# First expert block gathered by engine copies, b2 added ahead of the slot table, POOL's weight split moved behind DVE's tables

## Chip, cores and metric

The kernel runs on one core of a Trainium2 chip. The metric is the device time of one execution in microseconds, the median of several runs. One further execution is recorded by the hardware profiler; its trace is what the rows below are read from. Engines are called PE (TensorE, matmul), DVE (VectorE), ACT (ScalarE), POOL (GpSimd) and SP (SyncE, which here issues DMAs). PEld is TensorE's weight load. A name with a q (ACTq) is the instruction sequencer of an engine, which runs ahead of the engine's own work.

## What is computed

A block of a transformer on x of 128 batches x 64 positions x 128 features: layer norm, cross attention with 16 heads of 8 features against a context, a residual, then a second layer norm and a mixture of experts that routes whole batches.

```python
x = x + xattn(layernorm(x), ctx, ctx, Wq, Wk, Wv, Wo)
x = x + ffn(layernorm(x))

# ffn: b=128 batches, s=64, d=128, F=512, E=8 experts, two of them per batch
rw = softmax(x.mean(axis=1) @ Wr + br)            # one routing row per batch
tk_w, tk_i = top_k(repeat(rw, s), 2)
tk_w = softmax(tk_w)
h = gelu(einsum('nd,edf->enf', x_flat, W1) + b1)
expert_out = einsum('enf,efd->end', h, W2) + b2
out = einsum('ne,end->nd', cw, expert_out)         # cw: the two weights per token
y = out + x
return (y - mean(y)) / sqrt(var(y) + 1e-5) * gamma + beta
```

## The kernel before

**Stages.** Attention fills the span up to about 362 us, the routing and the hand-over to the experts lie between about 363 and 398 us, the experts run until shortly before the end, and a third layer norm closes. All of the change lies in the hand-over. Each engine has one program of its own, written out by hand, and they meet only in semaphores (`wait_ge`, `then_inc`). So the order of the lines of an engine is the order of its work, and an instruction that waits holds everything behind it on that engine.

**Routing.** After attention YT holds the normed, transposed activations z, and Z2 (`z_hi_lo`) holds them split into two parts that the matmuls take, 64 positions per batch. DVE works out the two experts of every batch in short dependent steps (L835 to L854), TensorE sums them over batches (L454 to L459), and DVE builds one-hot tables of 128 x 368 (L869 to L875). A slot is one batch in one expert's queue; eight slots make a block, which is the unit of expert work (512 tokens). From the tables TensorE makes the slot table (L461, L462), which DVE writes as integers (`slot_batch_int`, L878, semaphore v_r at 6), and the slot weights (L468, copied by DVE at L882). `block_starts_int` (L865, semaphore v_st) tells where each expert's blocks begin. Every engine loads these integers into registers, as bounds of its loops and as addresses (L222, `load_values`).

**b2.** TensorE computes the b2 term of every batch (L459) into a PSUM bank, ACT copies it to SBUF as B2C (L659), and it is added to YT for all 128 batches. DVE adds batches 0 to 63 in eight instructions of 128x512 that read the term from PSUM (L923), ACT adds 64 to 95 in 32 instructions of 128x64 (L656), and POOL adds 96 to 127 in four of 128x512 (L1131). DVE waits for all of them before it combines the first expert's output.

**The first block.** Its eight batches are gathered from Z2 into XG (`gathered`): three by DMAs that ACT issues (L669), two by DMAs of SP (L287), three by copies of POOL (L1121). The second block takes five DMAs of SP (L244) and three copies of POOL. ACT does 12 of its 32 adds ahead of the slot table and 20 behind its DMAs; then a nop (L672) gives a_g its first value, on which TensorE's first expert matmul waits as well as on the gather. DVE makes its slot weights, the first expert's b1 (L918), the centring matrix and its adds, and loads its bounds last.

**First weights.** ACT casts the weights of expert 0 to their high part (L639, L640); POOL subtracts for the low part (L1114, L1115) as soon as these are there, which is in the middle of DVE's routing steps. SP then loads expert 2's weights into the freed buffer ahead of everything else it waits for.

**Steady loop.** For each block and each of four hidden parts TensorE runs three matmuls of the first layer of the next block (L484 to L486) and three of the second layer of this one (L497 to L499). ACT makes gelu and its high part (L683, L687), DVE the low parts of three of the four (L893) and the combine, POOL the fourth low part (L1138), the copies of the block after next and, in the first blocks, x + beta (L1058).

TensorE has two groups of four matmuls whose result nobody reads (L464, L470, called fillers below), one behind the slot table's matmuls and one behind the slot weights'.

Of the kernel before, what the change touches and what calls it, by code (L numbers as in the profile page):

```python
# [34 lines left out]
GB = 8  # L35
# [3 lines left out]
SPG = 5  # L39
VB2, AB2 = 8, 12  # L40
ACG = 3
NOBATCH = NB
# [19 lines left out]
def build(nc, x, ctxT, wq, wk, wv, wo, w1, b1, w2, b2, wr, br, gamma, beta, out):  # L62
    es = ExitStack()
    with es:
# [136 lines left out]

        d_xg, g_xg, d_x0 = sem("d_gathered"), sem("g_gathered"), sem("d_gathered_first")
        a_whi, g_w0, v_w, v_b1 = (sem("a_weights_hi"), sem("g_weights_0_split"), sem("v_weights_split"),
# [32 lines left out]
        def _(sp):  # L236
# [40 lines left out]

            sp.wait_ge(g_w0, 2)
            load_expert(w1[2], w2[2], 0)
            sp.wait_ge(v_st, 1)  # L280
# [3 lines left out]
            sp.wait_ge(g_const, 6)  # L284
            b = slot_batches(mybir.EngineType.SP, 0, ACG, SPG - ACG)
            for k in range(ACG, SPG):
                sp.dma_start(XG[:, 0, k, :, :].bitcast(F32),  # L287
                             Z2[:, bass.ds(b[k - ACG], 1), :, :].bitcast(F32)).then_inc(d_x0, 16)
            gather(1, slot_batches(mybir.EngineType.SP, 1, 0, SPG))
            for e in range(E):  # L290
                with sp.Fori(bounds[e], bounds[e + 1]) as g:
                    b = slot_batches(mybir.EngineType.SP, g + 2, 0, SPG)
                    sp.wait_ge(d_xg, 16 * SPG * (g + 1))
                    sp.nop().then_inc(s_go, 1)
                    sp.wait_ge(p_h, FC * (g + 1))
# [21 lines left out]
        def _(pe):  # L317
# [150 lines left out]
            nc.tensor.matmul(J1[:, 0:SLOTS], ones[:, :], OH[:, 1, :], start=True, stop=True).then_inc(p_r, 1)  # L468
            for n in range(4):
                nc.tensor.matmul(bank[3][:, 0:128], ident[:, :], ones[:, :], start=True, stop=True)  # L470


            def first_layer(n, parity, par, c):

                if c == 0:
                    if isinstance(n, int):
                        pe.wait_ge(d_x0, 16 * SPG)
                    else:
                        pe.wait_ge(d_xg, 16 * SPG * n)
                    pe.wait_ge(g_xg, (GB - SPG) * (n + 1))  # L480
                pe.wait_ge(a_g, FC * n + (c + 1))
                cols, ps = slice(128 * c, 128 * c + 128), bank[c][:, :]
                hi, lo = (XG[:, bass.ds(parity, 1), :, j, :].rearrange("p o b q -> p (o b) q") for j in range(2))
                nc.tensor.matmul(ps, W1H[:, par, cols], hi, start=True, stop=False)  # L484
                nc.tensor.matmul(ps, W1L[:, par, cols], hi, start=False, stop=False)  # L485
                nc.tensor.matmul(ps, W1H[:, par, cols], lo, start=False, stop=True).then_inc(p_h, 1)  # L486
# [46 lines left out]
        def _(act):  # L533
# [124 lines left out]
            act.wait_ge(p_b2, 1)  # L658
            nc.scalar.activation(B2C[:, :], B2Y[:, :], ACT.Copy).then_inc(a_b2, 1)  # L659
            act.wait_ge(v_st, 1)  # L660
            bounds = expert_bounds(mybir.EngineType.Activation)
            act.wait_ge(a_b2, 1)
            add_b2(range(8 * VB2, 8 * VB2 + 12))
            act.wait_ge(v_r, 6)
# [3 lines left out]
            for k in range(ACG):  # L668
                act.dma_start(XG[:, 0, k, :, :].bitcast(F32),  # L669
                              Z2[:, bass.ds(b[k], 1), :, :].bitcast(F32)).then_inc(d_x0, 16)  # L670
            add_b2(range(8 * VB2 + 12, 8 * AB2))
            act.nop().then_inc(a_g, FC)  # L672
            act.wait_ge(v_b1, 1)
# [38 lines left out]
        def _(dve):  # L712
# [155 lines left out]
            for n, onehot in enumerate((PICK1, PICK2)):  # L868
# [6 lines left out]
            nc.vector.scalar_tensor_tensor(OH[:, 1, :], OH[:, 1, :], RV[:, 12:13], CW[:, :],  # L875
                                           ALU.mult, ALU.add).then_inc(v_r, 1)
            dve.wait_ge(p_r, 4)
            nc.vector.scalar_tensor_tensor(IDX[:, :], J0[0:1, 0:SLOTS], float(NOBATCH), iota_f[0:1, :],  # L878
                                           ALU.add, ALU.add).then_inc(v_r, 1)
            dve.wait_ge(v_r, 6)  # L880
            dve.wait_ge(p_r, 5)
# [32 lines left out]

            dve.nop().then_inc(v_gl, 3)
            dve.nop().then_inc(v_c, 2 * GB)
            dve.nop().then_inc(v_w, 1)
            nc.vector.tensor_copy(B1E[:, 0, :], B1A[:, 0, :]).then_inc(v_b1, 1)  # L918
            nc.vector.tensor_scalar(CEN[:, :], ident[:, :], -1.0 / D, None, ALU.add).then_inc(v_cen, 1)
            dve.wait_ge(a_b2, 1)  # L920
            for n in range(VB2):
                yt = YT[:, 512 * n:512 * n + 512].rearrange("p (b q) -> p b q", q=S)
                nc.vector.tensor_tensor(yt, yt, B2Y[:, 8 * n:8 * n + 8].unsqueeze(2).to_broadcast([128, 8, S]),  # L923
                                        ALU.add).then_inc(v_b2, 1)
            dve.wait_ge(v_r, 7)
            dve.wait_ge(g_const, 6)
            dve.wait_ge(v_st, 1)
            bounds = expert_bounds(mybir.EngineType.DVE)
            for e in range(E):
                split_gelu(bounds[e])  # L930
                if e == 0:
                    dve.wait_ge(v_b2, VB2)
                    dve.wait_ge(a_b2y, 8 * (AB2 - VB2))
                    dve.wait_ge(g_b2, NB // 8 - AB2)
                if e > 0:
                    combine(bounds[e] - 1)
                if e + 1 < E:
                    split_lo(e + 1, (e + 1) % 2)
                with dve.Fori(bounds[e] + 1, bounds[e + 1]) as g:
                    split_gelu(g)  # L940
                    combine(g - 1)
# [35 lines left out]
        def _(pool):  # L977
# [134 lines left out]

            pool.wait_ge(a_whi, 2)
            nc.gpsimd.tensor_tensor(W1L[:, 0, :], W1R[:, 0, :], W1H[:, 0, :], ALU.subtract).then_inc(g_w0, 1)  # L1114
            nc.gpsimd.tensor_tensor(W2L[:, 0, :], W2R[:, 0, :], W2H[:, 0, :], ALU.subtract).then_inc(g_w0, 1)  # L1115
            pool.nop().then_inc(g_gl, 1)

            def gather(g, b):

                for k in range(SPG, GB):  # L1120
                    nc.gpsimd.tensor_copy(XG[:, bass.ds(g & 1, 1), k, :, :],  # L1121
                                          Z2[:, bass.ds(b[k - SPG], 1), :, :].bitcast(F32)).then_inc(g_xg, 1)

            pool.wait_ge(v_r, 6)
            gather(0, slot_batches(mybir.EngineType.Pool, 0, SPG, GB - SPG))
            gather(1, slot_batches(mybir.EngineType.Pool, 1, SPG, GB - SPG))
            blocks = pool.value_load(STI[0:1, E:E + 1], min_val=2 * NB // GB, max_val=MAXBLK)
            pool.wait_ge(a_b2, 1)
            for n in range(AB2, NB // 8):
                yt = YT[:, 512 * n:512 * n + 512].rearrange("p (b q) -> p b q", q=S)  # L1130
# [59 lines left out]
```

## Time and profile before

| | us |
|---|---|
| median of 3 runs | 625.79 |
| lowest, highest | 624.58, 625.92 |
| the profiled execution, whole | 625.34 |
| its span, first to last instruction | 623.6 |
| busy: PE, DVE, ACT, POOL | 550.3, 521.8, 485.9, 464.7 |
| mean granted clock of TensorE | 0.976 |

Busy time is summed over an engine's instructions within the span. The granted clock is a share of the full speed. The page also has a chain of waits: followed back from the last instruction, at each step to what released it. Times of rows are microseconds from the start of the span.

### The profile page before, as it was taken

What the parts mean: (1) busy time and instruction counts of PE and PEld (TensorE: products, weight loads), DVE (VectorE), ACT (ScalarE), POOL (GpSimd) and SP (SyncE); (2) the same over time, 40 slices, a digit from 0 to 9 for tenths busy, and PEclk for the clock granted to TensorE, in tenths of its full rate; (3) what the DMA queues carried; (4) which work ended last, traced back from release to release, by engine and by line L of the source; (5) the groups of instructions that cost most, each with busy time, mean ns of one, the idle gap of its engine ahead of it and who ended that gap; (6) DMA issues with size and microseconds to landing.
All of it is one profiled execution on the core that took longest, in us unless ns stands there. A gap on an engine that the chain in (4) does not pass through costs nothing.

```text
span 623.6 us, 18950 instructions
## 1 busy us (share of the span) xinstructions
PE 550.3 (88%) x4481; PEld 385.7 (62%) x4481; DVE 521.8 (84%) x1473; ACT 485.9 (78%) x1124; POOL 464.7 (75%) x815
## 2 busy tenths in 40 slices
PE   3899999999999999999999716999999999999782
PEld 2455655556556556555565514788888788888662
DVE  2889898898989898989989756888888888898676
ACT  3677888888787878888887725988888888898494
POOL 5788999999999999999999754755555655554355
PEclk9999999999999999999999967999999999999998
DMA  3010100010010101000020002123322332222135
GB/s 103 27 35 11 35 25 20 22 32 27 8 34 25 34 8 34 25 24 18 17 76 2 2 1 75 56 59 89 98 63 63 89 93 59 85 73 64 44 101 169
DMA packets 55585, 30.03 MB, mean 48 GB/s; under 512 B 4857, under 2 KB 54529, under 8 KB 55553
## 3 DMA queue, kind: packets, MB, share of 16 engines
q1 hardware_dynamic: 55120, 29.47, 16.0%
q8 instruction: 12, 0.20, 0.1%
q10 hardware_dynamic: 432, 0.20, 0.1%
q14 instruction: 21, 0.16, 0.1%
HBM read 13.00 MB, written 4.19 MB: 28 GB/s over the span
## 4 chain that ended last, share of the span: by engine, by line
PE 56%; ACT 14%; DVE 12%; issue 11%; POOL 2%; DVEq 2%; ACTq 2%; DMA 0%; POOLq 0%
PE bank_pair L365 6%; PE scores_banks L354 6%; ACT v_blocks L540 5%; PE scores_banks L484 5%; PE bank_pair L497 5%; PE scores_banks L486 5%; PE scores_banks L485 5%; PE bank_pair L499 5%; PE bank_pair L498 5%; PE bank_pair L378 4%; ACT probs L591 3%; PE bank L328 2%; ACT xn L564 2%; DVE gelu L953 2%; PE bank L390 2%
## 5 line engine op out<-in xcount | busy, mean ns | idle before, releaser
L1072 POOL TENSOR_TENSOR probs<-probs,row_sum_recip 128x512 f32<-128x512 f32 x128 | 133.7, 1045 | 14.7 <-DVE row_sum_recip L792 12.5
L591 ACT ACTIVATE probs<-scores_shifted 128x512 f32<-128x512 f32 x128 | 80.8, 631 | 51.3 <-DVE scores_shifted L786 49.9
L683 ACT ACTIVATE gelu<-scores_banks,b_expert 128x512 f32<-128x512 f32 x144 | 98.5, 690 | 26.3 <-PE scores_banks L486 19.5
L1121 POOL CAST gathered<-z_hi_lo (+1 forms) x114 | 45.9, 438 | 88.7 <-PE scores_banks L486 78.6
L779 DVE TENSOR_REDUCE row_sum<-probs 128x8 f32<-128x512 f32 x128 | 87.1, 680 | 28.7 <-ACT probs L591 28.7
L776 DVE TENSOR_REDUCE row_max<-scores_banks 128x8 f32<-128x512 f32 x128 | 86.9, 679 | 9.1 <-PE scores_banks L354 8.4
L354 PE MATMUL scores_banks<-k_by_head,qT 32*64 32x256 f32 x1024 | 85.0, 401 | 10.3 <-POOL k_by_head L1040 10.2
L902 DVE SCALAR_TENSOR_TENSOR zT_then_yT<-bank_pair,slot_weight,zT_then_yT x288 | 74.7, 282 | 16.9 <-issue 15.5
L786 DVE TENSOR_TENSOR scores_shifted<-scores_banks,row_max 128x512 f32<-128x512 f32 x128 | 86.6, 677 | 0.0
L600 ACT ACTIVATE probsT<-bank_pair 128x512 f32<-128x512 f32 x128 | 76.0, 594 | 13.4 <-PE bank_pair L365 12.6
L365 PE MATMUL bank_pair<-ident,probs 128*128 128x128 f32 x512 | 83.9, 286 | 0.3 <-POOL probs L1072 0.2
L1040 POOL TENSOR_TENSOR k_by_head<-xnT_and_kT,mask_j 128x256 f32<-128x256 f32 x128 | 75.9, 616 | 4.3 <-ACT xnT_and_kT L550 4.3
L893 DVE TENSOR_TENSOR gelu_lo<-gelu,gelu_hi 128x512 fp32r<-128x512 f32 x108 | 71.5, 697 | 5.3 <-ACT gelu_hi L687 2.3
L687 ACT ACTIVATE gelu_hi<-scores_banks,b_expert 128x512 fp32r<-128x512 f32 x108 | 74.6, 691 | 0.0
L365 PEld LDWEIGHTS bank_pair<-ident,probs 128*128 128x128 f32 x512 | 53.5, 140 | 26.0 <-issue 24.4
L378 PE MATMUL bank_pair<-probsT,v_blocks 128*32 128x128 f32 x1024 | 54.5, 284 | 6.7 <-ACT attnT L611 3.8
L484 PE MATMUL scores_banks<-gathered,w_hi 128*128 (+1 forms) x144 | 56.7, 394 | 2.7 <-ACTq L672 2.0
L497 PE MATMUL bank_pair<-gelu_hi,w_hi 128*128 128x512 f32 x144 | 56.5, 392 | 1.2 <-DVE gelu_lo L893 1.1
L486 PE MATMUL scores_banks<-gathered,w_hi 128*128 (+1 forms) x144 | 56.1, 389 | 0.0
L498 PE MATMUL bank_pair<-gelu_hi,w_lo 128*128 128x512 f32 x144 | 56.1, 389 | 0.0
L499 PE MATMUL bank_pair<-gelu_lo,w_hi 128*128 128x512 f32 x144 | 56.0, 389 | 0.0
L485 PE MATMUL scores_banks<-gathered,w_lo 128*128 (+1 forms) x144 | 56.0, 389 | 0.0
(168 smaller groups left out, 1162.6 us busy)
## 6 DMA issues: line engine op xcount, KB each, us to landing
gathered<-z_hi_lo SPq DMA_DIRECT2D x187, 64.0 KB, 1.8
x_res<-in_x SPq DMA_DIRECT2D x16, 256.0 KB, 2.7
ctxT_pair<-in_ctxT SPq DMA_DIRECT2D x32, 128.0 KB, 2.0
w_raw<-in_w SPq DMA_DIRECT2D x16, 256.0 KB, 3.1
out<-gelu SPq DMA_DIRECT2D x16, 256.0 KB, 2.3
gathered<-z_hi_lo ACTq DMA_DIRECT2D x3, 64.0 KB, 1.9
wq<-in_wq SPq DMA_DIRECT2D x1, 64.0 KB, 2.4
wk<-in_wk SPq DMA_DIRECT2D x1, 64.0 KB, 2.3
```

The lines of the kernel that those rows point to most:

```text
L354: mm = nc.tensor.matmul(ps[64 * (r % 2):64 * (r % 2) + 64, r // 2, :], QT[rows, par, s, :], KM[rows, par, s, :, :].rearrange("p a k -> p ( ...
L365: mm = nc.tensor.transpose(T_ps[:, 128 * b:128 * b + 128], PP[:, k % 4, 128 * b:128 * b + 128], ident[:, :])
L484: nc.tensor.matmul(ps, W1H[:, par, cols], hi, start=True, stop=False)
L485: nc.tensor.matmul(ps, W1L[:, par, cols], hi, start=False, stop=False)
L486: nc.tensor.matmul(ps, W1H[:, par, cols], lo, start=False, stop=True).then_inc(p_h, 1)
L497: nc.tensor.matmul(ps, W2H[:, par, cols], GH[:, c, :], start=(c == 0), stop=False)
L498: nc.tensor.matmul(ps, W2L[:, par, cols], GH[:, c, :], start=False, stop=False)
L499: nc.tensor.matmul(ps, W2H[:, par, cols], GL[:, c, :], start=False, stop=(c == FC - 1)).then_inc(p_l2, 1)
L591: nc.scalar.activation(PP[:, (u - 1) % 4, :], SS[:, (u - 1) % 2, :], ACT.Exp, scale=SCALE).then_inc(a_exp, 1)
L683: nc.scalar.activation(G[:, c, :], bank[c][:, :], ACT.Gelu, bias=b1e).then_inc(a_g if c == 0 else a_gp, 1)
L779: nc.vector.reduce_sum(SM[:, k % 2, :], PP[:, k % 4, :].rearrange("p (n k) -> p n k", k=S), AX.X).then_inc(v_sum, 1)
L1072: nc.gpsimd.tensor_tensor(pp, pp, RC[:, k % 2, :].unsqueeze(2).to_broadcast([128, 8, S]), ALU.mult).then_inc(g_norm, 1)
```

## The change

Five things are done. POOL's split of expert 0's weights waits for DVE's tables (v_r at 5) and stands ahead of POOL's gather. The first block is gathered without DMAs: ACT copies its slots 0 to 3 and POOL 4 to 7, each with a semaphore of its own (a_x0, g_x0); the nop that gives TensorE a_g stands behind ACT's adds and ahead of its register loads. The b2 adds are dealt anew: DVE takes 9 instructions, three between its tables and the slot table and six right behind the slot table; ACT takes 24 batches, all ahead of its register loads; POOL keeps its four. SP gathers the second block first and loads expert 2's weights behind it. TensorE's second group of fillers is dropped. The constants and the order on DVE follow.

```diff
-VB2, AB2 = 8, 12
-ACG = 3
+V1B2, V2B2, A1B2 = 3, 9, 12
+ACG = 4
@@ SP
-            sp.wait_ge(g_w0, 2)
-            load_expert(w1[2], w2[2], 0)
             sp.wait_ge(v_st, 1)
             bounds = expert_bounds(mybir.EngineType.SP)
             sp.wait_ge(v_r, 6)
             sp.wait_ge(g_zl, NP)
             sp.wait_ge(g_const, 6)
-            b = slot_batches(mybir.EngineType.SP, 0, ACG, SPG - ACG)
-            for k in range(ACG, SPG):
-                sp.dma_start(XG[:, 0, k, :, :].bitcast(F32),
-                             Z2[:, bass.ds(b[k - ACG], 1), :, :].bitcast(F32)).then_inc(d_x0, 16)
             gather(1, slot_batches(mybir.EngineType.SP, 1, 0, SPG))
+            sp.wait_ge(g_w0, 2)
+            load_expert(w1[2], w2[2], 0)
@@ PE
             nc.tensor.matmul(J1[:, 0:SLOTS], ones[:, :], OH[:, 1, :], start=True, stop=True).then_inc(p_r, 1)
-            for n in range(4):
-                nc.tensor.matmul(bank[3][:, 0:128], ident[:, :], ones[:, :], start=True, stop=True)
...
                     if isinstance(n, int):
-                        pe.wait_ge(d_x0, 16 * SPG)
+                        pe.wait_ge(a_x0, ACG)
+                        pe.wait_ge(g_x0, GB - ACG)
                     else:
                         pe.wait_ge(d_xg, 16 * SPG * n)
-                    pe.wait_ge(g_xg, (GB - SPG) * (n + 1))
+                        pe.wait_ge(g_xg, (GB - SPG) * n)
@@ ACT
+            act.wait_ge(a_b2, 1)
+            add_b2(range(8 * V2B2, 8 * A1B2))
+            act.nop().then_inc(a_g, FC)
             act.wait_ge(v_st, 1)
             bounds = expert_bounds(mybir.EngineType.Activation)
-            act.wait_ge(a_b2, 1)
-            add_b2(range(8 * VB2, 8 * VB2 + 12))
             act.wait_ge(v_r, 6)
...
             for k in range(ACG):
-                act.dma_start(XG[:, 0, k, :, :].bitcast(F32),
-                              Z2[:, bass.ds(b[k], 1), :, :].bitcast(F32)).then_inc(d_x0, 16)
-            add_b2(range(8 * VB2 + 12, 8 * AB2))
-            act.nop().then_inc(a_g, FC)
+                nc.scalar.activation(XG[:, 0, k, :, :], Z2[:, bass.ds(b[k], 1), :, :].rearrange("p o j q -> p (o j) q")
+                                     .bitcast(F32), ACT.Copy).then_inc(a_x0, 1)
@@ DVE
+            nc.vector.tensor_copy(B1E[:, 0, :], B1A[:, 0, :]).then_inc(v_b1, 1)
...
+            dve.wait_ge(a_b2, 1)
+            add_b2(0, V1B2)
             dve.wait_ge(p_r, 4)
             nc.vector.scalar_tensor_tensor(IDX[:, :], J0[0:1, 0:SLOTS], float(NOBATCH), iota_f[0:1, :],
                                            ALU.add, ALU.add).then_inc(v_r, 1)
+            add_b2(V1B2, V2B2)
+            bounds = expert_bounds(mybir.EngineType.DVE)
             dve.wait_ge(v_r, 6)
             dve.wait_ge(p_r, 5)
             nc.vector.tensor_copy(CW[:, :], J1[:, 0:SLOTS]).then_inc(v_r, 1)
...
-            nc.vector.tensor_copy(B1E[:, 0, :], B1A[:, 0, :]).then_inc(v_b1, 1)
             nc.vector.tensor_scalar(CEN[:, :], ident[:, :], -1.0 / D, None, ALU.add).then_inc(v_cen, 1)
-            dve.wait_ge(a_b2, 1)
-            for n in range(VB2):
...
-            dve.wait_ge(v_st, 1)
-            bounds = expert_bounds(mybir.EngineType.DVE)
@@ POOL
-            pool.wait_ge(a_whi, 2)
-            nc.gpsimd.tensor_tensor(W1L[:, 0, :], W1R[:, 0, :], W1H[:, 0, :], ALU.subtract).then_inc(g_w0, 1)
-            nc.gpsimd.tensor_tensor(W2L[:, 0, :], W2R[:, 0, :], W2H[:, 0, :], ALU.subtract).then_inc(g_w0, 1)
...
+            pool.wait_ge(a_whi, 2)
+            pool.wait_ge(v_r, 5)
+            nc.gpsimd.tensor_tensor(W1L[:, 0, :], W1R[:, 0, :], W1H[:, 0, :], ALU.subtract).then_inc(g_w0, 1)
+            nc.gpsimd.tensor_tensor(W2L[:, 0, :], W2R[:, 0, :], W2H[:, 0, :], ALU.subtract).then_inc(g_w0, 1)
             pool.wait_ge(v_r, 6)
-            gather(0, slot_batches(mybir.EngineType.Pool, 0, SPG, GB - SPG))
+            b0 = slot_batches(mybir.EngineType.Pool, 0, ACG, GB - ACG)
+            for k in range(ACG, GB):
+                nc.gpsimd.tensor_copy(XG[:, 0, k, :, :], Z2[:, bass.ds(b0[k - ACG], 1), :, :].bitcast(F32)
+                                      ).then_inc(g_x0, 1)
             gather(1, slot_batches(mybir.EngineType.Pool, 1, SPG, GB - SPG))
```

## Rows read from the trace of the kernel before

**Rows 1.** Windows: us, busy (instructions) of PE, PEld, DVE, ACT, POOL; PEclk; DMA share; GB/s.

```profile
420.00:520.00 100.00, 99.82 (x438) 81.51 (x437) 86.66 (x233) 86.06 (x135) 58.78 (x91) 1.00 0.29 82
```

**Rows 2.** Chain of waits, 370 to 425: start us, us, what.

```profile
384.39 2.08 ACT zT_then_yT L656 x9
...
386.60 0.28 PE scores_banks L484
...
397.83 0.49 PE bank_pair L497
...
400.18 0.23 PE scores_banks L484
```

**Rows 3.** Line L672, ACT's nop: duration ns, first and last start, then who waited.

```profile
L672 ACTq EVENT_SEMAPHORE  x1: 17/17/17, 386.4 to 386.4; - x1
```

**Rows 4.** Timeline, 369.2 to 372.1: start us, us, engine, line, operation, tiles, count.

```profile
370.56 1.26 POOL L1114 TENSOR_TENSOR w_lo<-w_raw,w_hi 128x512 fp32r<-128x512 f32 x1 [2.74 <-ACT w_hi L640]
...
370.57 1.27 DVE L854 TENSOR_TENSOR router<-router 128x8 f32<-128x8 f32 x1
```

**Rows 5.** Timeline of DVE, 366 to 395.

```profile
375.01 0.17 DVE L869 TENSOR_TENSOR router<-router 128x8 f32<-128x8 f32 x1
...
378.19 0.59 DVE L875 SCALAR_TENSOR_TENSOR probs<-probs,router_cols,slot_weight 128x368 f32<-128x368 f32 x1
...
380.97 0.53 DVE L878 SCALAR_TENSOR_TENSOR slot_batch_int<-bank,iota_slot_of_block 1x368 int32<-1x368 f32 x1 [2.19 <-PE bank L462]
...
384.32 0.26 DVE L918 COPY b_expert<-b_all 128x4 f32<-128x4 f32 x1
...
384.62 4.86 DVE L923 TENSOR_TENSOR zT_then_yT<-zT_then_yT,bank_pair 128x512 f32<-128x512 f32 x8
```

**Rows 6.** Timeline of ACT and its DMA issues, 366 to 395.

```profile
375.40 0.28 ACT L659 ACTIVATE b_of_batch<-bank_pair 128x128 f32<-128x128 f32 x1 [3.41 <-PE bank_pair L459]
...
382.38 1.96 ACTq L669 DMA_DIRECT2D gathered<-z_hi_lo  x3
...
384.39 4.89 ACT L656 ACTIVATE zT_then_yT<-zT_then_yT,b_of_batch 128x64 f32<-128x64 f32 x20 [1.86 <-issue]
...
389.19 1.25 ACT L683 ACTIVATE gelu<-scores_banks,b_expert 128x512 f32<-128x512 f32 x2
```

**Rows 7.** Line L222, the register loads: duration ns min/median/max, first and last start.

```profile
L222 ACTq FUSED_REGOPS  x8: 147/147/178, 377.4 to 379.3; - x8
...
L222 ACTq TENSOR_LOAD <-block_starts_int x1: 1979/1979/1979, 375.4 to 375.4; - x1
...
L222 ACTq TENSOR_LOAD <-slot_batch_int x1: 724/724/724, 381.5 to 381.5; - x1
...
L222 DVEq TENSOR_LOAD <-block_starts_int x1: 2289/2289/2289, 384.6 to 384.6; - x1
```

**Rows 8.** Timeline of POOL, 366 to 392 and 387 to 398.

```profile
382.65 0.77 POOL L1121 CAST gathered<-z_hi_lo 128x128 fp32r x3 [9.60 <-issue]
...
384.66 4.05 POOL L1131 TENSOR_TENSOR zT_then_yT<-zT_then_yT,b_of_batch 128x512 f32<-128x512 f32 x4
...
389.91 1.98 POOL L1121 CAST gathered<-z_hi_lo  x3 [0.50 <-PE scores_banks L486]
...
393.38 1.30 POOL L1138 TENSOR_TENSOR gelu_lo<-gelu,gelu_hi 128x512 fp32r<-128x512 f32 x1 [1.49 <-ACT gelu_hi L687]
```

**Rows 9.** Timeline, 360 to 385, SP's issues; page, part 6: landing us.

```profile
384.17 1.15 SPq L244 DMA_DIRECT2D gathered<-z_hi_lo  x2
...
gathered<-z_hi_lo SPq DMA_DIRECT2D x187, 64.0 KB, 1.8
```

**Rows 10.** Timeline of PE, 374 to 386.

```profile
380.86 1.92 PE L464 MATMUL scores_banks<-ones,ident 128*128 128x128 f32 x8
...
383.60 1.05 PE L470 MATMUL scores_banks<-ones,ident 128*128 128x128 f32 x8
```

**Rows 11.** Windows with the granted clock; columns as in rows 1.

```profile
385.00:386.00 1.00, 0.00 (x0) 0.00 (x0) 1.00 (x3) 1.00 (x5) 1.00 (x2) 1.00 0.46 135
```

More of the change, by code:

```diff
@@ L200, in build @@
         p_r, v_r, a_r, v_rt = sem("p_route"), sem("v_route"), sem("a_route"), sem("v_top_two")
-        d_xg, g_xg, d_x0 = sem("d_gathered"), sem("g_gathered"), sem("d_gathered_first")
+        d_xg, g_xg, a_x0, g_x0 = (sem("d_gathered"), sem("g_gathered"), sem("a_gathered_first"),
+                                  sem("g_gathered_first"))
         a_whi, g_w0, v_w, v_b1 = (sem("a_weights_hi"), sem("g_weights_0_split"), sem("v_weights_split"),
@@ L876, in _, with add_b2 @@
                                            ALU.mult, ALU.add).then_inc(v_r, 1)
+            nc.vector.tensor_copy(B1E[:, 0, :], B1A[:, 0, :]).then_inc(v_b1, 1)
+            def add_b2(first, last):
+                for n in range(first, last):
+                    yt = YT[:, 512 * n:512 * n + 512].rearrange("p (b q) -> p b q", q=S)
+                    nc.vector.tensor_tensor(yt, yt, B2Y[:, 8 * n:8 * n + 8].unsqueeze(2).to_broadcast([128, 8, S]),
+                                            ALU.add).then_inc(v_b2, 1)
+            dve.nop().then_inc(v_gl, 3)
+            dve.nop().then_inc(v_c, 2 * GB)
+            dve.nop().then_inc(v_w, 1)
+            dve.wait_ge(a_b2, 1)
+            add_b2(0, V1B2)
             dve.wait_ge(p_r, 4)
@@ L913, in split_lo @@
                                         ALU.subtract).then_inc(v_w, 1)
-            dve.nop().then_inc(v_gl, 3)
-            dve.nop().then_inc(v_c, 2 * GB)
-            dve.nop().then_inc(v_w, 1)
-            nc.vector.tensor_copy(B1E[:, 0, :], B1A[:, 0, :]).then_inc(v_b1, 1)
             nc.vector.tensor_scalar(CEN[:, :], ident[:, :], -1.0 / D, None, ALU.add).then_inc(v_cen, 1)
-            dve.wait_ge(a_b2, 1)
-            for n in range(VB2):
-                yt = YT[:, 512 * n:512 * n + 512].rearrange("p (b q) -> p b q", q=S)
-                nc.vector.tensor_tensor(yt, yt, B2Y[:, 8 * n:8 * n + 8].unsqueeze(2).to_broadcast([128, 8, S]),
-                                        ALU.add).then_inc(v_b2, 1)
             dve.wait_ge(v_r, 7)
             dve.wait_ge(g_const, 6)
-            dve.wait_ge(v_st, 1)
-            bounds = expert_bounds(mybir.EngineType.DVE)
             for e in range(E):
@@ L931, in _ @@
                 if e == 0:
-                    dve.wait_ge(v_b2, VB2)
-                    dve.wait_ge(a_b2y, 8 * (AB2 - VB2))
-                    dve.wait_ge(g_b2, NB // 8 - AB2)
+                    dve.wait_ge(v_b2, V2B2)
+                    dve.wait_ge(a_b2y, 8 * (A1B2 - V2B2))
+                    dve.wait_ge(g_b2, NB // 8 - A1B2)
                 if e > 0:
@@ L1128, in _ @@
             pool.wait_ge(a_b2, 1)
-            for n in range(AB2, NB // 8):
+            for n in range(A1B2, NB // 8):
                 yt = YT[:, 512 * n:512 * n + 512].rearrange("p (b q) -> p b q", q=S)
```

## The prediction

> **What bounds the kernel now.** I read the windows first. Over the expert phase TensorE is busy 99.82 of 100 us at the full granted clock (PEclk 1.00) [rows 1], and none of its work there is edited. What is earned ahead of that stretch reaches the end whole, and nothing can be earned inside it. The edits all lie in the hand-over between attention and experts, where the chain of waits is not on TensorE. Read that chain in order of time: ACT's b2 adds, then the first expert matmul at 386.60, then a last hole that ends at 397.83, and from there one matmul after another every 0.23 us [rows 2]. So the question is how much earlier that matmul of 397.83 (second layer of the second block) comes.
>
> Two things hold the hand-over. TensorE's first matmul is released by ACT's nop at L672, which passes at 386.4 [rows 3], while the three gather transfers that ACT issues ahead of it start only at 382.38 [rows 6]. Then ACT is still adding b2 until 384.39 + 4.89 = 389.28, so the first gelu starts at 389.19 although its matmuls were done some 1.7 us earlier (386.60 plus three matmuls is 387.5).
>
> **The change part by part**, in the times of this trace.
>
> *POOL's weight split leaves the routing chain.* L854 on DVE, a 128x8 operation, took 1.27 us; POOL's L1114 ran from 370.56 to 371.82 and L854 from 370.57 to 371.84 [rows 4]. The same form at L869 takes 0.17 us [rows 5]. L854 feeds TensorE's next routing step, so the path gets 1.27 - 0.17 = 1.10 us shorter. Bounds: 0 if something else stretched L854, 1.10 if it is POOL. I take 1.10: the ends of the two instructions agree within 0.02 us, as if L854 had waited for L1114. The end of DVE's tables (L875, 378.19 + 0.59 = 378.78) becomes 377.68. The page "SBUF — State Buffer" of the Trainium skill (section on the two sides) says that DVE operations with two SBUF inputs, and those in a two-port mode, exclude a POOL operation that reads SBUF, and that whoever comes second waits for the whole instruction. The overlap of L854 and L1114 agrees.
>
> *The split goes behind L875, beside DVE's next work.* There it costs POOL the same 1.26 + 1.27 us, 377.8 to 380.3, free by the time the slot table exists. Beside it DVE copies b1 for expert 0 and makes three b2 adds. The adds read PSUM: eight of them beside POOL's own adds took (4.86 - 0.67)/7 = 0.60 us apart [rows 5, 8], so three cost 1.9 us. The b1 copy took 0.26 us beside POOL's copies [rows 5]; it follows L875 without a wait, so it should start before POOL does, and costs 0.17 (the small form of L869) to 0.26. DVE is free at 379.8 to 379.9. The slot table (L878) waits for TensorE until 380.97 - 1.10 = 379.87, so the adds lie in a wait that is there anyway. The table is done at 379.87 + 0.53 = 380.4. If POOL came first, the copy would wait as L854 did, 1.10 us, and the table would come at 381.5, still ahead of ACT's bounds (381.6, next item). I take no cost. By the skill's page on SBUF the adds, with one input in PSUM, are free beside POOL, and the copy is what can lose.
>
> *ACT adds first, then loads, then copies.* B2C is ready at 375.40 + 0.28 - 1.10 = 374.6 [rows 6]. The 24 adds go at (4.89 - 0.33)/19 = 0.24 us apart [rows 6], 374.65 to 380.5. Behind them in ACT's order come the nop for TensorE (early, so it holds nobody now), the load of the expert bounds, the load of four slots, and four copies. How soon does the sequencer get past 24 queued adds? At 386.4 it was past 20 adds of which (386.4 - 384.39)/0.24 had let nine start [rows 3, 6], so 11 stood ahead unstarted. By that row it passes the 24 after 13 have started, at 377.5. The bounds load takes 1.98 us and its eight checks another 2.1 (377.4 to 379.5) [rows 7], done at 381.6, later than the table. The slot load takes 0.72 us, with the register step 0.85: first copy at 382.5. No copy of 128x128 by ACT stands in these rows. Below it are the 128x64 adds, 0.24 apart, above it the 128x512 gelus, 1.25 for two of 0.68, so 0.57 apart [rows 6]; the width is nearest to the adds, and on the line between the two it is 0.29. I take 0.30 (ends 0.24 and 0.57) with 0.38 for the last, so 382.5 + 3 x 0.30 + 0.38 = 383.8. First expert matmul at 383.9. If the loads had to wait for the last add (380.5), it would be 386.9; if nothing held the sequencer, 383.3. I go by the 11 of the row; fewer is rival 2.
>
> *POOL's four copies*: slot load and register steps 1.15 as before (380.97 + 0.53 = 381.50 to 382.65), then 4 x 0.26 [rows 5, 8]: 382.6, ahead of ACT.
>
> *SP* issues the second block's five transfers straight after the table, from 381.2 instead of 384.17, 0.64 us apart, landing 1.8 us after issue [rows 9]: 385.6. They are wanted at 383.9 + 12 x 0.23 = 386.6. The weights of expert 2 now load behind them instead of at 373; they are wanted only a whole expert later, beyond 395. Cost none.
>
> *TensorE* came to the second fillers at 383.60 [rows 10]; without them it waits from 383.60 - 1.10 = 382.5 on, so the four dropped fillers cost nothing by themselves.
>
> *DVE* does six adds after the table, to 380.4 + 3.7 = 384.1; its bounds load (2.29 us [rows 7], and checks that took 2.1 on ACT) runs meanwhile, to about 384.8; slot weights and centring are two short operations behind it, done before 386. Its first instruction behind them needs the first gelu, whose end stood at 389.19 + 0.68 = 389.87 [rows 6], so it can come up to 3.9 earlier.
>
> **The sum.** First gelu: 383.9 + 1.0 = 384.9 instead of 389.19, 4.3 earlier; ACT's last gelu_hi of the first block, on which POOL's gelu_lo waited until 393.38, then ends near 389.1. POOL: its four adds start some 0.8 earlier (1.10 less one more copy), so 383.8 to 387.9, x plus beta to 388.65 (it took 0.70: from 388.71 to 0.50 ahead of 389.91), the third block's copies (0.8 us alone) to 389.45. Then gelu_lo, 393.38 before, starts at 389.5 [rows 8] and ends at 390.8 instead of 394.68. DVE's split of expert 1's weights stands behind that instruction, and from its end to the matmul at 397.83 went 3.15 us; 390.8 + 3.15 = 393.95. TensorE needs 39 matmuls from the first to there (13 groups of three: four of the first block's first layer, nine of the interleaved loop), 39 x 0.23 = 8.9 us, 392.8 from 383.9, so it is not last. The gain is 397.83 - 393.95 = 3.9 us. Against the profiled execution's own 625.34 us that is 621.4. The median of the runs shown is 625.79, 0.45 above the profiled one, and their scatter is 1.3; I leave the number on the profiled one.
>
> **Rivals.**
> 1. *ACT's loads wait for the adds.* First matmul 386.4 to 386.9, so nothing earned there; but ACT has no adds left, so the first gelu comes at 387.4 to 387.9 and the gain is 1.3 to 1.8: 623.5 to 624.0. For it: the loads' place behind 24 adds. Against: 11 adds passed [rows 3]. Chance 0.16.
> 2. *ACT gets past fewer adds than 11.* With three fewer the loads begin three adds, 0.7 us, later, the first matmul comes at 384.6, gelu_lo on POOL ends at 391.2, and the gain is 3.5: 621.8. Against: the nop of L672 [rows 3]. Chance 0.10. The page "TensorE: Matmul & The Clock Gate" of the Trainium skill (the table of figures at its head) has this rule: ACT's queue holds eight, in strict order. The trace here does not agree with it, with 11 unstarted adds ahead of the nop.
> 3. *POOL becomes the bound.* If its third-block copies take the 1.98 us that they took at 389.91 beside DVE's splits [rows 8], gelu_lo ends at 391.95, the matmul comes at 395.1, gain 2.7: 622.6. Against: DVE has its splits done by then. Chance 0.16.
> 4. *L854 is not freed*: L854 was long for a reason of its own, and everything above comes 1.10 later; gain 2.8, 622.5. Against: the equal ends in [rows 4]. Chance 0.03.
> 5. *Slower: TensorE's clock.* With the fillers gone, TensorE idles between 382.5 and 383.9 and the granted clock could fall to the lower level (1.2 of 2.4 GHz). The eight filler instructions took 1.92 us mostly at the lower level and 1.05 at the higher, a factor of 1.83 [rows 10], so a matmul costs 0.19 us more. From 20 matmuls at the lower level the gain is gone; all 39 give 7.4 us, and 383.9 + 8.9 + 7.4 = 400.2: 627.7. Against it: from 384.65 to 386.60 it idled 1.95 us, and the clock in 385 to 386 still read 1.00 with no matmul in it [rows 11]. Chance 0.03.
>
> **How the numbers follow.** The forecast (3.0 to 5.0 gained, the spread being ACT's copies, the 0.6 us that TensorE could earn if nobody else were late, and POOL) has 0.49, without rival 2, which lies inside it; the rest, 0.03, is mishaps. The range takes in the forecast, rivals 2 to 4 and most of rival 1, with half a us for scatter: 620.0 to 624.0. About 0.2% (1.25 us) is what a measurement of this kernel tells from no change. Faster by more: 0.88 (forecast, rivals 2 to 4, most of 1). Within: 0.08 (the rest of 1, some of the mishaps). Slower: 0.04 (rival 5 and the other mishaps).
>
> **What would show it.** L854 at 0.17 us; L878 about 1.1 us earlier; ACT's bounds load starting while its adds still run; the first expert matmul released by an ACT copy at about 383.9; the first gelu about 1.0 later; the steady stretch beginning near 394. Wrong if ACT's load starts after its last add, if POOL's gelu_lo is what the matmul of the second block waits for beyond 391, or if L484's first matmuls are longer than 0.23 us apart.

## The result and the profile after

| | before | after |
|---|---|---|
| median, us | 625.49 (22 runs) | 622.66 (22 runs) |
| lowest, highest, us | 622.83, 628.11 | 619.35, 624.74 |
| span of the profiled execution, us | 623.6 | 620.8 |

The ratio is 0.9952, 95% interval 0.9939 to 0.9965: 3.0 us faster, 2.2 to 3.8. The forecast was 3.9 us and 621.4, with a range from 620.0 to 624.0; 3.9 us lies just above the interval.

Two executions can't be laid over each other from the start of the span, because attention ends at different times. The first routing step on DVE starts at 364.21 before and at 365.92 after. I count all places from there.

| from the first routing step, us | before | forecast | after |
|---|---|---|---|
| slot table starts | 16.76 | 15.66 | 15.65 |
| ACT's nop | 22.2 | 13.3 | 13.4 |
| ACT's first copy starts, last copy ends | – | 18.3, 19.6 | 17.84, 18.75 |
| first expert matmul | 22.39 | 19.7 | 18.96 |
| first gelu | 24.98 | 20.7 | 20.08 |
| first second-layer matmul (first block) | 27.07 | – | 24.06 |
| POOL's first gelu_lo ends | 30.47 | 26.6 | 28.27 |
| second layer of the second block | 33.62 | 29.7 | 30.11 |

The hand-over is 3.5 us shorter. The two spans differ by 2.8 us, since attention ended 1.7 us later in this execution and everything behind the second block's second layer took 1.0 us less. Both are scatter: over all 14 traces, whatever the kernel, that last part took 224.6 to 226.4 us, and for attention see e0.

Timeline of DVE after (start us, us, engine, line, operation, tiles, count):

```profile
372.28 0.17 DVE L849 TENSOR_TENSOR router<-router 128x8 f32<-128x8 f32 x1
...
381.57 0.53 DVE L887 SCALAR_TENSOR_TENSOR slot_batch_int<-bank,iota_slot_of_block 1x368 int32<-1x368 f32 x1 [0.33 <-PE bank L459]
...
387.02 1.27 DVE L902 CAST gelu_hi<-gelu 128x512 fp32r<-128x512 f32 x1
388.32 3.25 DVE L904 TENSOR_TENSOR gelu_lo<-gelu,gelu_hi 128x512 fp32r<-128x512 f32 x3
391.50 0.26 DVE L920 COPY b_expert<-b_all 128x4 f32<-128x4 f32 x1
```

L849 is the L854 of [rows 4]: 0.17 us instead of 1.27. The slot table follows 1.1 us earlier, 0.33 us after DVE came free, so the three adds ahead of it cost nothing. The cast and the subtractions of the first gelu are the surprise: the cast that took 0.43 us before (0.46 in the mean of the steady loop) took 1.27, and three subtractions that took about 0.7 each took 3.25 together. L920 is the first instruction of DVE's split of expert 1's weights.

Timeline of POOL after:

```profile
379.53 1.29 POOL L1123 TENSOR_TENSOR w_lo<-w_raw,w_hi 128x512 fp32r<-128x512 f32 x1 [10.01 <-DVE probs L870]
...
384.95 4.24 POOL L1135 TENSOR_TENSOR zT_then_yT<-zT_then_yT,b_of_batch 128x512 f32<-128x512 f32 x4
389.15 1.17 POOL L1058 TENSOR_TENSOR x_res<-x_res,beta_bc 128x256 f32<-128x256 f32 x1
390.27 2.23 POOL L1118 CAST gathered<-z_hi_lo  x3
392.46 1.73 POOL L1142 TENSOR_TENSOR gelu_lo<-gelu,gelu_hi 128x512 fp32r<-128x512 f32 x1
```

POOL's four adds lie at 384.95 to 389.19, over DVE's cast and first subtraction. Before, the same adds lay beside DVE's own adds, which read PSUM, and cost them nothing: these came 0.60 us apart [rows 5, 8], as they also do in e5 below, where POOL adds nothing. That an instruction of DVE or POOL is held until one of the other engine has ended is called the lock below.

Timeline of ACT, then lines L658 (its nop) and L223 (its register loads; duration ns, first and last start):

```profile
376.30 5.84 ACT L652 ACTIVATE zT_then_yT<-zT_then_yT,b_of_batch 128x64 f32<-128x64 f32 x24
383.76 0.91 ACT L666 ACTIVATE gathered<-z_hi_lo 128x128 fp32r x4 [1.62 <-issue]
386.00 1.33 ACT L678 ACTIVATE gelu<-scores_banks,b_expert 128x512 f32<-128x512 f32 x2 [1.33 <-issue]
```

```profile
L658 ACTq EVENT_SEMAPHORE  x1: 17/17/17, 379.3 to 379.3; - x1
...
L223 ACTq TENSOR_LOAD <-slot_batch_int x1: 324/324/324, 383.3 to 383.3; - x1
```

The nop passed 3.0 us after the first add, when 13 of 24 had started: again 11 unstarted adds ahead of it. ACT then idled 1.62 us for its own loads. The slot load took 0.32 us, not 0.72, and the four copies 0.91 together, 0.2 apart.

Timeline of TensorE and two windows (columns as in rows 1):

```profile
383.48 1.59 PE L465 MATMUL bank<-probs,ones 128*128 128x368 f32 x2
384.88 0.57 PE L480 MATMUL scores_banks<-gathered,w_hi 128*128 128x512 f32 x1
...
389.98 0.49 PE L493 MATMUL bank_pair<-gelu_hi,w_hi 128*128 128x512 f32 x1 [1.25 <-DVE gelu_lo L904]
```

```profile
384.00:385.00 1.00, 1.00 (x3) 0.15 (x1) 1.00 (x2) 0.67 (x4) 0.82 (x4) 0.50 0.43 127
385.00:386.00 1.00, 1.00 (x6) 0.83 (x6) 0.68 (x2) 0.00 (x1) 1.00 (x2) 0.96 0.24 70
```

The first expert matmul follows straight on the slot weights (L465), which ran at the lower level of the clock and took 1.59 us instead of 0.88. Then TensorE has a hole (time without a matmul) of 1.25 us ahead of the first second-layer matmul, for DVE's gelu_lo.

### The profile page after: what moved, and what is told of

It is laid out like the page before. It is cut to its first block, busy times and chain, and to the rows that moved or that the text cites. A ratio compares the mean times of both kernels' runs of the same rounds, so it can differ in the third digit from the quotient of the medians.

```text
span 620.8 us, 18962 instructions
## 1 busy us (share of the span) xinstructions
PE 552.1 (89%) x4473; PEld 386.2 (62%) x4473; DVE 523.9 (84%) x1474; ACT 485.5 (78%) x1120; POOL 465.9 (75%) x816
## 4 chain that ended last, share of the span: by engine, by line
PE 37%; POOL 32%; issue 19%; DVE 7%; ACT 2%; POOLq 1%; DVEq 1%; DMA 0%; ACTq 0%
POOL k_by_head L1040 9%; POOL probs L1072 8%; POOL ln_rstd L1021 7%; PE scores_banks L480 5%; PE bank_pair L493 5%; PE scores_banks L482 5%; PE scores_banks L481 5%; PE bank_pair L494 5%; PE bank_pair L495 5%; DVE gelu L953 2%; POOL ln_shift L1019 2%; POOL z_hi_lo L1051 2%; POOL z_hi_lo L1053 2%; POOL ln_rstd L1018 2%; PE scores_banks L351 1%
## 5 line engine op out<-in xcount | busy, mean ns | idle before, releaser
L678 ACT ACTIVATE gelu<-scores_banks,b_expert 128x512 f32<-128x512 f32 x144 | 98.6, 691 | 28.5 <-PE scores_banks L482 20.7
L596 ACT ACTIVATE probsT<-bank_pair 128x512 f32<-128x512 f32 x128 | 75.9, 593 | 13.4 <-PE bank_pair L362 12.6
L904 DVE TENSOR_TENSOR gelu_lo<-gelu,gelu_hi 128x512 fp32r<-128x512 f32 x108 | 73.1, 713 | 5.1 <-ACT gelu_hi L682 2.2
```

The source lines that it names most:

```text
L678: nc.scalar.activation(G[:, c, :], bank[c][:, :], ACT.Gelu, bias=b1e).then_inc(a_g if c == 0 else a_gp, 1)
```

## The experiments

Each kernel was timed against the kernel before, and the ratio stands with its interval. An interval of about 0.0035 is 2.2 us wide, so differences of less than that between two versions are read from places in the traces. Up to the first second-layer matmul these repeated within 0.1 us. SL1, the first second-layer matmul of the second block, did not: it came at 30.11 in the first profile of the change and at 30.44 in e0, so 0.35 us of SL1 in a single trace tell nothing.

**e0, the changed kernel again.**

> The changed kernel once more, as the mark for the others on the same chip. All places below are counted from the first routing step on DVE, since the attention ahead of it ends at different times in different executions (364.21 us before, 365.92 us after). Theory (the hand-over is shorter by about 3.5 us; the rest is scatter of attention and tail): first expert matmul 19.0, first gelu 20.1, first second-layer matmul of the second block 30.1, time 2.5 to 3.5 us below before. Rival (the change makes attention itself slower, 1.7 us): the first routing step lies again near 365.9 in every execution of the changed kernel and the time is at most 3 us below before.

Ratio 0.9955 (0.9939 to 0.9972). First matmul 18.97, gelu 20.09, SL1 30.44. The first routing step came at 365.25; over the 12 profiled executions of the changed kernel and its variants it came at 363.43 to 366.09, mean 364.7; in the kernel before at 364.21 and in e2, a variant of that, at 365.44. The rival falls: attention only scatters.

**e1 and e2, POOL's split alone.** e1 is the changed kernel with

```diff
             pool.wait_ge(a_whi, 2)
-            pool.wait_ge(v_r, 5)
```

> The changed kernel with POOL's split of the first weights back at its old place, in the middle of DVE's routing steps. Theory (the 1.10 us of the routing path reaches the end): the 128x8 operation takes 1.27 us again, everything behind it is 1.1 us later (first matmul 20.1, second block's second layer 31.2), time 1.1 us above e0. Rival (ACT's register loads and TensorE's own low clock decide the first matmul, so the routing path has slack): at most 0.3 us above e0.

and e2 the kernel before with the line below and, as it must, SP's load of expert 2's weights behind its gathers:

```diff
             pool.wait_ge(a_whi, 2)
+            pool.wait_ge(v_r, 5)
```

> The kernel before with one part of the change alone: POOL's split behind DVE's tables (and, as it must, the load of expert 2's weights behind SP's gathers). Theory: second block's second layer at 33.6 - 1.1 = 32.5 from the first routing step, time 1.1 us below before. Rival: the first matmul is held by ACT's nop, which comes when ACT's queue has room, and nothing is gained: 0 to 0.3 us.

e1: first matmul 20.07 and first second layer 25.18, both 1.1 later than e0; SL1 31.14, 0.7 later than e0 and 1.0 later than the first profile of the change. e2: SL1 32.44, 1.2 earlier than before. The traces bear the theory out from both sides. The times can't: e1 is at 0.9957 (0.9940 to 0.9974), as e0, but an interval of 1.1 us to either side has room for the 0.7 to 1.0 us of its trace. e2 is at 0.9964 (0.9950 to 0.9978), which is 1.4 to 3.1 us below the kernel before, more than the 1.2 us of its trace; what it gained besides stays open.

**e3 and e13, the first block by transfers again.** The changed kernel with three transfers issued by ACT in place of its copies

```diff
-                nc.scalar.activation(XG[:, 0, k, :, :], Z2[:, bass.ds(b[k], 1), :, :]..., ACT.Copy).then_inc(a_x0, 1)
+                act.dma_start(XG[:, 0, k, :, :].bitcast(F32),
+                              Z2[:, bass.ds(b[k], 1), :, :].bitcast(F32)).then_inc(d_x0, 16)
```

and two by SP ahead of the second block's; POOL copies three:

> The changed kernel with its first block gathered as before: three transfers issued by ACT, two by SP ahead of the second block's, three copies by POOL; the order of the b2 adds stays new. Theory (the copies are worth what the transfers take longer): ACT's transfers start at 17.85 from the first routing step, the third is issued 1.4 us later and lands 1.9 us after, first matmul at 21.2 instead of 18.97, first gelu 22.2 instead of 20.1, second block's second layer 1.5 to 2.2 us later than in e0, time as much above e0. Rival (the adds of POOL and the late weights decide what follows, the first matmul has slack): 0.5 us or less.

First matmul 21.82, gelu 23.42, SL1 32.78, 2.3 us later than e0, and ratio 1.0011 (0.9998 to 1.0024): without the copies nothing that can be measured is left of the gain. ACT's last transfer landed at 21.62, and the first matmul came 2.85 us later than in e0. Behind it TensorE lost still more. Timeline and a window of e3:

```profile
385.25 0.66 PE L484 MATMUL scores_banks<-gathered,w_hi 128*128 128x512 f32 x1 [2.92 <-DVE slot_weight L897]
385.71 0.63 PE L485 MATMUL scores_banks<-gathered,w_lo 128*128 128x512 f32 x1
```

```profile
385.50:386.00 0.50, 0.50 (x2) 0.40 (x2) 0.00 (x0) 0.00 (x0) 0.50 (x2) 0.50 0.26 55
```

After 2.92 us without a matmul the granted clock fell, and eight matmuls ran at the lower level, 0.43 us apart instead of 0.23. SL1 still came only 2.3 us later than in e0, because TensorE, late itself, has no hole ahead of its first second layer. (The releaser named is not the one: DVE's slot weights were done at 384.5, the last transfer landed at 385.1.) Was it the dropped fillers? e13 puts them back:

```diff
             nc.tensor.matmul(J1[:, 0:SLOTS], ones[:, :], OH[:, 1, :], start=True, stop=True).then_inc(p_r, 1)
+            for n in range(4):
+                nc.tensor.matmul(bank[3][:, 0:128], ident[:, :], ones[:, :], start=True, stop=True)
```

> e3 (first block gathered by transfers again) with TensorE's second group of four fillers put back. In e3 TensorE had no matmul for 2.92 us ahead of the first block, its granted clock fell from 1.00 to 0.50, and the first eight or nine matmuls came 0.43 us apart instead of 0.23. Theory (the fillers shorten that pause, as before the change, and hold the clock): granted clock 1.00 through the first block, first matmul still at 21.2 to 21.8 from the first routing step, first block's last first-layer matmul 1.6 us earlier than in e3, second block's second layer 1.0 to 1.7 us earlier than e3's 32.78. Rival (the clock falls whatever stands there, or the later engines hide it): 0.3 us or less.

First matmul 21.86, SL1 32.51, only 0.27 earlier than e3. The clock fell here too, four matmuls later. Timeline of e13:

```profile
387.95 0.47 PE L486 MATMUL scores_banks<-gathered,w_hi 128*128 128x512 f32 x1 [2.53 <-DVE slot_weight L899]
...
389.44 0.63 PE L488 MATMUL scores_banks<-gathered,w_hi 128*128 128x512 f32 x1
```

So the theory of the fillers falls: they did not hold the clock over the pause of 2.53 us that was left. The ratio of e13, 0.9975 (0.9955 to 0.9995), is lower than that of e3 by more than 0.27 us explains; that stays open.

**e4, ACT's order as before.** The changed kernel with

```diff
-            act.wait_ge(a_b2, 1)
-            add_b2(range(8 * V2B2, 8 * A1B2))
-            act.nop().then_inc(a_g, FC)
             act.wait_ge(v_st, 1)
             bounds = expert_bounds(mybir.EngineType.Activation)
+            act.wait_ge(a_b2, 1)
+            add_b2(range(8 * V2B2, 8 * V2B2 + 12))
...
+            add_b2(range(8 * V2B2 + 12, 8 * A1B2))
+            act.nop().then_inc(a_g, FC)
```

> The changed kernel with ACT's order as before: expert bounds first, then 12 b2 adds, the four copies, the other 12 adds, the nop. Theory (it is the adds behind the gather that keep ACT from the first gelu): first matmul at 19.0 as in e0 (TensorE itself comes free only then), first gelu at 21.3 instead of 20.1, second block's second layer 0.7 to 1.2 us later. Rival (DVE comes to the first gelu's split late anyway, at 21.1 and then behind POOL's adds, so ACT has slack): 0.3 us or less.

The copies came earlier (17.09), since the loads no longer stood behind 24 adds, and so did the first matmul (18.19). The first gelu came 0.7 us later (20.76), the first second layer at 24.06 as in e0, SL1 at 31.22, 0.8 later than e0. Timelines of DVE and TensorE in e4:

```profile
385.17 0.74 DVE L903 CAST gelu_hi<-gelu 128x512 fp32r<-128x512 f32 x1 [0.44 <-ACT gelu L679]
385.95 3.25 DVE L905 TENSOR_TENSOR gelu_lo<-gelu,gelu_hi 128x512 fp32r<-128x512 f32 x3
```

```profile
385.40 0.49 PE L480 MATMUL scores_banks<-gathered,w_hi 128*128 x1 [0.58 <-ACT gelu L679]
...
387.60 0.49 PE L493 MATMUL bank_pair<-gelu_hi,w_hi 128*128 128x512 f32 x1 [1.24 <-DVE gelu_lo L905]
...
388.61 0.63 PE L480 MATMUL scores_banks<-gathered,w_hi 128*128 x1
```

Up to the first second layer the rival holds: DVE's first split has the slack of which it spoke, 0.7 us, and the later gelu cost nothing. SL1 came out as the theory said, but by another way. Behind the holes of 0.58 and 1.24 us the granted clock fell, and eight matmuls came 0.43 us apart, which is 1.6 us; from the first second layer to SL1 TensorE waited for nobody. So e4 doesn't show what ACT's order is worth behind the first second layer. The ratio, 0.9952 (0.9937 to 0.9967), can't tell it from e0.

**e5, POOL's adds left out.** The changed kernel with

```diff
-                nc.gpsimd.tensor_tensor(yt, yt, B2C[:, 8 * n:8 * n + 8]..., ALU.add).then_inc(g_b2, 1)
+                pool.nop().then_inc(g_b2, 1)
```

> The changed kernel without POOL's four b2 additions (batches 96 to 127 get no b2, left out). Theory (DVE's split of the first gelu waits for them in turn; 128x512 cast 1.27 us instead of 0.43, three subtractions 3.25 instead of 2.09): cast 0.43 us again, TensorE's hole of 1.25 us ahead of the first block's second layer shrinks to 0.3 or less, second block's second layer 0.8 to 1.2 us earlier than e0, time as much below e0. Rival (ACT's gelu chain is what the second block waits for, the lock is hidden): 0.3 us or less.

Timelines of DVE and TensorE in e5:

```profile
385.14 0.42 DVE L902 CAST gelu_hi<-gelu 128x512 fp32r<-128x512 f32 x1
385.60 1.29 DVE L904 TENSOR_TENSOR gelu_lo<-gelu,gelu_hi 128x512 fp32r<-128x512 f32 x2
```

```profile
393.21 0.49 PE L480 MATMUL scores_banks<-gathered,w_hi 128*128 x1 [1.60 <-POOL gathered L1118]
```

The cast took 0.42 us again, the first second layer came at 22.66 instead of 24.07, and the hole ahead of it was gone. So the lock is shown. But SL1 came at 29.96, only 0.5 earlier than in e0, less than the theory's 0.8: a new wait of 1.60 us stands ahead of the third block's first layer. POOL's copies for it had ended 5 us before; what it waited for are SP's transfers. Ratio 0.9934 (0.9915 to 0.9954).

**e8 and e9, expert 2's weights later.** SP's load behind the third block's gathers instead of the second's, with POOL's adds (e8) and without (e9). In the cut, `serve` is the loop's body, given a name:

```diff
+            def serve(g):
...
+            serve(0)
             sp.wait_ge(g_w0, 2)
             load_expert(w1[2], w2[2], 0)
             for e in range(E):
-                with sp.Fori(bounds[e], bounds[e + 1]) as g:
...
+                with sp.Fori(bounds[e] if e else 1, bounds[e + 1]) as g:
+                    serve(g)
```

> The changed kernel with SP's load of expert 2's weights moved behind the third block's gathers. Theory (those 512 KB fill SP's queue, one of the third block's five issues took 1.35 us instead of 0.51, and TensorE idles 0.36 us for that gather at 29.6 from the first routing step): all five issues 0.51 to 0.54 us, no wait of TensorE on the gather, second block's second layer 0.2 to 0.5 us earlier than e0; time within 0.5 us of e0. Rival (the third block waits for its slots to come free, not for the weights): issue times and the wait stay.

> The same without POOL's four b2 additions (batches 96 to 127 get no b2, left out). In e5, without these additions alone, TensorE's hole ahead of the first block's second layer went (24.07 to 22.66 from the first routing step), but a wait of 1.60 us for the third block's gather took its place and the second block's second layer came at 29.96 instead of 30.44. Theory (two limits stand one behind the other: the lock between POOL and DVE, then the gather delayed by the weights): both gone, 28.5 to 29.0, time 1.5 to 2 us below e0. Rival (the third block's gather cannot land before 29.5 whatever is queued ahead): 29.7 or later, time 0.7 us or less below e0.

e8: SL1 30.09, as early as in the first profile of the unaltered change (30.11), and ratio 0.9950 (0.9928 to 0.9971). The 0.36 us of e0 is not in every execution, so nothing is shown there. e9: SL1 29.08, 0.9 earlier than e5 and 1.4 earlier than e0, ratio 0.9940 (0.9918 to 0.9961). The weights were in the way once the lock was gone: with them ahead SP issued the third block's first transfer at 23.04 (e5), without at 22.21 (e9). That they filled the queue is not borne out, since one issue of the third block took 1.50 us in e8 and 1.33 in e9 without them ahead. What remains of the wait, 0.67 us, is the rival's part: these transfers start only when TensorE has left the first block's slots.

**e7, fillers ahead of the slot table.** The changed kernel with

```diff
+            for n in range(5):
+                nc.tensor.matmul(bank[3][:, 0:128], ident[:, :], ones[:, :], start=True, stop=True)
             pe.wait_ge(v_r, 4)
```

> The changed kernel with five fillers more on TensorE while it waits for DVE's tables, ahead of the slot table's matmuls. Theory of the clock (in the changed kernel the granted clock is 0.50 until 384 to 385, so slot table and slot weights run at the lower level, 1.43 and 1.59 us, and TensorE itself decides the first matmul at 18.97): slot weights in 0.9 us, slot table up to 0.5 us earlier, but the first matmul at 18.85 at the earliest, for ACT's copies end at 18.77; second block's second layer within 0.3 us of e0, time the same. Rival (the slot table decides all that follows): first matmul 0.5 us earlier and as much gained.

The slot table started at 15.24, 0.4 earlier, slot weights took 0.88, the first matmul came at 18.94 and SL1 at 29.98: the clock theory, with ACT's copies as the limit. Ratio 0.9944 (0.9922 to 0.9965). But the granted clock, 1.00 from 377 on, fell behind the pauses that the faster slot table left, 2.07 us ahead of the slot weights and 0.50 behind them (window of e7):

```profile
384.00:385.00 1.00, 1.00 (x4) 0.81 (x3) 1.00 (x2) 0.00 (x0) 1.00 (x2) 0.50 0.30 91
```

The first gelu came 0.4 later (20.51). It cost nothing more by luck: the slow matmuls filled the time that in e0 is the hole ahead of the first second layer, which came at 24.06 here and at 24.07 in e0.

**e10 and e12, versions meant to be faster.** e10 is e8 with

```diff
-V1B2, V2B2, A1B2 = 3, 9, 12
+V1B2, V2B2, A1B2 = 3, 10, 13
...
-            x_plus_beta(NP - 1)
             with pool.Fori(0, NP - 1) as g:
                 assist(g)
                 x_plus_beta(g)
+            x_plus_beta(NP - 1)
```

and e12 adds the five fillers of e7 and

```diff
-            add_b2(range(8 * V2B2, 8 * A1B2))
-            act.nop().then_inc(a_g, FC)
+            add_b2(range(8 * V2B2, 8 * V2B2 + 12))
             act.wait_ge(v_st, 1)
             bounds = expert_bounds(mybir.EngineType.Activation)
+            add_b2(range(8 * V2B2 + 12, 8 * A1B2))
+            act.nop().then_inc(a_g, FC)
```

> A version meant to be faster: expert 2's weights behind the third block's gathers, one of POOL's four b2 additions given to DVE (ten instead of nine, into the 0.75 us that DVE idles behind its adds), and POOL's x plus beta for the last pair put behind its other ones. Theory (the lock of POOL's adds on DVE's first gelu split costs 1.25 us of TensorE's time; one add and x plus beta less ahead give part of it back): second block's second layer at 29.1 to 29.7 instead of 30.1 to 30.4, time 0.5 to 1 us below e0. Rival (POOL's instructions that remain take their turns just the same, and the third block's gather is next): 30.0 or later, no difference in time.

> e10 with the five early fillers of e7 and with ACT's expert bounds loaded between its first 12 and its last 12 b2 adds. Theory (ACT's copies wait for its register loads, which begin only when 13 of its 24 adds have started; with the loads in the middle and TensorE at the higher clock the first matmul moves up): first copy at 17.1 to 17.4 instead of 17.85, first matmul at 18.1 to 18.5, second block's second layer at 28.6 to 29.2, time 1 to 1.5 us below e0. Rival (DVE comes to the first gelu at 21.1 in any case): first matmul earlier, but the second block's second layer as in e10.

e10: first second layer 23.38, SL1 28.98, ratio 0.9934 (0.9910 to 0.9958). e12: first copy 17.16, first matmul 18.26, SL1 28.51, ratio 0.9930 (0.9903 to 0.9957). Timelines of TensorE in e10 and in e12:

```profile
386.94 0.49 PE L498 MATMUL bank_pair<-gelu_hi,w_hi 128*128 128x512 f32 x1 [0.58 <-DVE gelu_lo L909]
```

```profile
387.91 0.49 PE L487 MATMUL scores_banks<-gathered,w_hi 128*128 x1 [0.70 <-DMA gathered<-z_hi_lo]
```

Less of POOL's work beside DVE's first split halves the hole (the later weights alone, e8, left it at 1.25). In e12 the next limit shows: the second block's transfers. Both SL1 lie 0.1 below what was expected. Both kernels compute the whole result, beat the kernel before, and by their traces beat the changed kernel by 1.1 to 1.9 us; by measured time their intervals overlap with its.

## Why the prediction was right or wrong

**Right: the routing path.** 1.10 us was forecast for L854 and 1.1 measured, from both sides (e1, e2). The rule that was weighed, on the page "SBUF — State Buffer" of the Trainium skill (section on the two sides), is borne out again by the rows of the changed kernel: 1.27 us for the cast beside POOL's adds, 0.42 without them (e5).

**Right: where ACT's loads come, with small terms too long.** The nop and the loads came where 11 unstarted adds put them, 13.4 against 13.3. The slot load (0.32 against 0.72 us) and the copies (0.91 against 1.28) were shorter. Rival 2 would have put the first matmul at 20.4; it came at 18.96. The queue of eight from the page "TensorE: Matmul & The Clock Gate" of the Trainium skill (table of figures) is again not what this trace shows.

**Missed: what TensorE does by itself.** The prediction has TensorE waiting from 382.5 on, which is 18.3 from the first routing step; TensorE came free at about 19.0, because its clock rose at about 19.1 (windows above; at 18.3 before) and L465 took 1.59 us. It cost nothing: the copies ended at 18.75, and in e8, where the slot weights were done at 18.68, the first matmul came at 18.97 as well.

**Missed: the path of the sum.** The sum goes from POOL's gelu_lo over "DVE's split of expert 1's weights stands behind that instruction" and a fixed 3.15 us to SL1, and says of TensorE "it is not last". Both failed. Timeline of DVE before:

```profile
394.47 0.23 DVE L909 COPY b_expert<-b_all 128x4 f32<-128x4 f32 x1 [1.59 <-ACT w_hi L640]
```

DVE's split began here 0.21 us before POOL's gelu_lo ended, and its releaser was ACT's part of those weights; the two were only close in time. After the change it began at 25.58 (L920), when POOL's gelu_lo had not started (26.54). e7 points the same way: POOL's gelu_lo ended 1.36 us earlier than in the first profile of the change, SL1 came 0.13 earlier.

What SL1 stood behind after the change is TensorE's own row of matmuls. From the first second layer, at 24.06, 24 matmuls take 5.5 us, and short waits add 0.6, of which POOL's gelu_lo accounts for 0.2. That first second layer could have come at 22.66 (e5) and was held by the lock for 1.4 us. The prediction looked for DVE and POOL in each other's way at the copy of b1 and found no cost there. It then moved both engines' next work earlier without asking again: POOL's four adds, which had run beside DVE's adds on PSUM, now run beside DVE's first gelu split, and that reads SBUF alone. So a cost of 1.4 us on the path that decides was put at nothing.

POOL's terms were mis-sized by the same lock. Its adds, x plus beta, the third block's copies and gelu_lo took 4.24, 1.17, 2.23 and 1.73 us instead of 4.05, 0.70, 0.8 and 1.30, and gelu_lo ended at 28.27 instead of 26.6. With the 3.15 us that would be 31.4 for SL1. It came at 30.11, 0.4 us behind the forecast of 29.7 (0.7 in e0). That the sum came so near is luck: it left out a cost on one path and added up another that did not bind. Rival 3 had POOL's slower copies, but not what followed from the lock: DVE waited for POOL, and POOL was not the bound.

**Missed: "Cost none" for the moved weights.** They cost 0.9 us as soon as the lock is out of the way (e5 against e9). In the changed kernel itself no cost is shown: the 0.36 us that TensorE waited in e0 were for a transfer issued at 25.77, after the weights had landed (24.44), which took 3.5 us to land instead of 1.8.

**The slower rival** had a real mechanism: the clock does fall in this place when the pause is longer (2.92 us in e3, 2.53 in e13). In the changed kernel the copies leave no pause for it.

## What to carry to other kernels

When a change pulls work forward, look up again which instructions of DVE and POOL now run side by side: a pair that cost nothing where DVE read PSUM cost up to 1.1 us here where both read SBUF. Before a sum is built on one instruction standing behind another, read the releaser of its row; two that lie 0.2 us apart need not be cause and effect. A hand-over has several limits close behind one another (here the lock, the third block's transfers, then the second's), so a single removal shows a third of its price, as in e5 (0.5 us of 1.4). And for small blocks of data that are already on chip, a few engine copies of 0.2 us each beat transfers that take 1.9 us to land.

## What the runs showed of the hardware that was not expected

TensorE's granted clock fell from 1.00 to 0.50 after pauses of 2.92 us (e3) and 2.53 us (e13, four matmuls into the block), in e7 where a pause of 2.07 us and one of 0.50 us stood close together, and in e4 behind 0.58 and 1.24 us. It did not fall after 1.95 us in the kernel before [rows 11], after 2.08 us in e12, or behind the hole of 1.25 us in the changed kernel. Fillers ahead of the pause changed it little (e13 against e3).

A register load from the same table took 0.72 us on ACT before, for three values, and 0.32 us after, for four, and ACT's 128x128 copies are 0.2 us apart, closer than its 128x64 adds with a bias (0.24).
